# Attention maxima through one transpose and GpSimd, and the first W1 chunk turned during the third layer norm

## What was changed

In the heads both maxima tiles become one tile, zeroed beforehand, in which the first 128 queries' four columns and the second 128 queries' four columns stand 32 columns apart; one transpose turns 36 columns. ScalarE copies the two groups of four rows with the shift into a small row tile `mrow`, and GpSimd spreads it over the four heads, between its rounded copies and its subtractions of the rope weights. ScalarE does its part ahead of the last exponential of the step. VectorE takes the first head's maxima one step earlier, and the maxima of W1's rows at another place. After Wo, TensorE turns all eight tiles of W1's first chunk during the layer norm (before: two before it, two behind the masked rows, four in the first product step), ScalarE copies them from PSUM to SBUF, and VectorE rounds them from there. The ring buffer of the third chunk is then loaded in one piece, and scaled in four whole rows rather than eight halves; one row of the second chunk is scaled by GpSimd. The second chunk's turns come two steps earlier.

```diff
-            nmax = [sb(ml, f"nmax{i}", [P, QT, GROUP]) for i in range(2)]
+            nmax = [rows_of_b1[:, 64 * i:64 * (i + 1)].rearrange("p (t h) -> p t h", t=QT) for i in range(2)]
...
-            def split_w(pool, g):
+            def split_w(pool, g, between=None):
                 landed(pool, g % 2, USE_ROPE + g // 2)
                 h, l, r = wh[g % 2], wl[g % 2], rope_raw(g % 2)
                 for i in range(2):
                     pool.tensor_copy(half_of(h, i), half_of(r, i)).then_inc(w_hi, 1)
+                if between is not None:
+                    between()
                 for i in range(2):
...
@@ turn_max
                         if g:
-                            pe.wait_ge(m_row, g)
-                        for t in range(QT):
-                            last = pe.transpose(bank[2][0:GROUP, t * P:(t + 1) * P], nmax[g % 2][:, t, :], ident[:, :])
-                        last.then_inc(nt_ready, 1)
+                            pe.wait_ge(m_small, g * QT)
+                        both = rows_of_b1[:, 64 * (g % 2):64 * (g % 2) + 32 + GROUP]
+                        pe.transpose(bank[2][0:32 + GROUP, 0:P], both, ident[:, :]).then_inc(nt_ready, 1)
...
@@ max_rows
                         act.wait_ge(nt_ready, g + 1)
-                        act.activation(qmix[g % QBUF][96:100, :, :],
-                                       bank[2][0:GROUP, 0:T].unsqueeze(1).to_broadcast([GROUP, GROUP, T]), ACT.Copy,
-                                       bias=SHIFT / RSQRT).then_inc(m_row, 1)
+                        if g:
+                            act.wait_ge(m_row, g)
+                        for t in range(QT):
+                            act.activation(mrow[96:100, t * P:(t + 1) * P], bank[2][32 * t:32 * t + GROUP, 0:P],
+                                           ACT.Copy, bias=SHIFT / RSQRT).then_inc(m_small, 1)
...
@@ heads_scalar
-                        if g == NG - 2:
-                            max_rows(g + 1)
+                        max_rows(g + 1)
                         exps(g, 3)
                         high_p(g, 3)
                         if g == NG - 2:
                             high_wo(5)
-                        else:
-                            max_rows(g + 1)
...
@@ heads_vector
+                    link(dve.memset(rows_of_b1[:, :], 0.0))
                     for g in range(FIRST, NG):
-                        maxima(g + 1, 0)
                         maxima(g + 1, 1)
+                        if g % 2 == 0 and g >= 0 and LATE + g // 2 < NF:
+                            maximum_w1(LATE + g // 2)
...
-                        low_p(g, 2)
                         if valid(g - 1):
                             stage_outputs(dve, g - 1)
+                        low_p(g, 2)
...
+                        maxima(g + 2, 0)
                         low_p(g, 3)
-                        if g % 2 == 1 and LATE + (g + 1) // 2 < NF:
-                            maximum_w1(LATE + (g + 1) // 2)
...
@@ heads_gpsimd
+                    def spread_max(g):
...
+                        pool.wait_ge(m_small, (g + 1) * QT)
...
+                        pool.tensor_copy(qmix[g % QBUF][96:100, :, :],
+                                         mrow[96:100, :].unsqueeze(1).to_broadcast([GROUP, GROUP, T])).then_inc(m_row, 1)
+                        pool.wait_ge(m_row, g + 1)
...
-                            split_w(pool, g + 3)
+                            split_w(pool, g + 3, lambda: spread_max(g))
+                        else:
+                            spread_max(g)
...
-            FIRST_BANK = (0, 1, 0, 1, 2, 3, 2, 3)
+            FIRST_BANK = (4, 5, 0, 1, 2, 0, 1, 2)
+            w1_turned_rows = hT[:, 2 * KT:4 * KT, :].rearrange("p (k a) q -> p k (a q)", a=2)
...
-            SCALE_AT_FIRST = ((), (0,), (1,), (2, 3), (), (), (), ())
+            SCALE_AT_FIRST = ((), (2,), (3,), (), (), (), (), ())
...
-                    sp.wait_ge(hb_ready, KT // 2)
-                    sp.dma_start(raw(0)[:, :, 0:HALF], w1_t[2][:, :, 0:HALF]).then_inc(w1_left, 16)
                     sp.wait_ge(hb_ready, KT)
-                    load(sp, 0, raw(0)[:, :, HALF:], w1_t[2][:, :, HALF:])
+                    load(sp, 0, raw(0), w1_t[2])
...
@@ first_turn
-                        if k in (2, 3):
-                            pe.wait_ge(b_ready, 4 + k - 1)
+                        if k == 2:
+                            pe.wait_ge(x2_done, 2)
                         elif k == 4:
-                            pe.wait_ge(q1_b, 2)
-                        elif k == 5:
-                            pe.wait_ge(q1_lo, 4)
-                        elif k in (6, 7):
-                            pe.wait_ge(b_ready, 4 + k - 1)
+                            pe.wait_ge(x2_done, 3)
+                        elif k >= 5:
+                            pe.wait_ge(w1_out, k - 2)
...
                     def w1_turned():
                         pe.wait_ge(t_ready, CH)
-                        pe.wait_ge(x2_done, QT)
-                        for k in range(2):
+                        for k in range(4):
                             first_turn(k)
-                        keep_warm(pe, 4, 8)
+                        keep_warm(pe, 6, 2)
+                        for k in (4, 5):
+                            first_turn(k)
+                        keep_warm(pe, 6, 2)
+                        pe.wait_ge(w1_out, 2)
                     def between_rows():
                         pe.wait_ge(x2_done, 2 * QT)
-                        keep_warm(pe, 2, 6)
+                        keep_warm(pe, 3, 2)
+                        for k in (6, 7):
+                            first_turn(k)
+                        keep_warm(pe, 3, 3)
                     def masked_rows():
+                        pe.wait_ge(w1_out, KT)
                         keep_warm(pe, 2, 10)
...
-                            first_turn(2 + h)
+                            if h == 0:
+                                keep_warm(pe, 2, 2)
...
-                    SECOND_TURNS = ((), (), (), (0,), (1, 2), (3, 4), (5,), (6,))
+                    SECOND_TURNS = ((), (0,), (1,), (2,), (3,), (4,), (5,), (6,))
                     def first_step():
-                        first_turn(4)
...
-                            if k in (1, 2, 3):
-                                first_turn(k + 4)
-                            if k == 3:
+                            if k == 1:
                                 pe.wait_ge(t_ready, 2 * CH)
...
@@ scalar engine, behind the heads
+                    def turned_out(k):
+                        act.wait_ge(hb_ready, k + 1)
+                        act.activation(w1_turned_rows[:, k, :], bank[FIRST_BANK[k]][:, :], ACT.Copy).then_inc(w1_out, 1)
+                    for k in (0, 1):
+                        turned_out(k)
                     layernorm_root(act, 2, 0)
+                    turned_out(2)
                     for h in range(2):
                         y_row_act(act, 2, 0, h, onat)
+                    for k in (3, 4):
+                        turned_out(k)
+                    layernorm_root(act, 2, 1)
+                    turned_out(5)
+                    y_row_act(act, 2, 1, 1, onat)
+                    for k in (6, 7):
+                        turned_out(k)
                     landed(act, 1, USE_W1)
-                    scale_w1(act, 1, 0)
-                    layernorm_root(act, 2, 1)
-                    y_row_act(act, 2, 1, 1, onat)
...
@@ GpSimd, behind the heads
+                    pool.tensor_scalar(raw(1)[:, 0, :], raw(1)[:, 0, :], rw1[:, CH:CH + 1], None, ALU.mult).then_inc(t_ready, 1)
...
@@ first_rounded
-                        dve.wait_ge(hb_ready, k + 1)
+                        dve.wait_ge(w1_out, k + 1)
...
-                        dve.tensor_scalar(rnd[k % 4][:, :], bank[FIRST_BANK[k]][:, :], m, m, ALU.add, ALU.subtract).then_inc(b_ready, 1)
+                        dve.tensor_scalar(rnd[k % 4][:, :], w1_turned_rows[:, k, :], m, m, ALU.add, ALU.subtract).then_inc(b_ready, 1)
```

More of the change, by code:

```diff
@@ L96, in build @@
         bqc, bkc, b2c = (sb(top, n, [P, KT]) for n in ("bqc", "bkc", "b2c"))
-        b1rows = sb(top, "b1rows", [NF, P])
+        rows_of_b1 = sb(top, "rows_of_b1", [P, P])
+        b1rows = rows_of_b1[0:NF, :]
         b1c = sb(top, "b1c", [P, NF])
@@ L247, in build @@
             wk_hi, wk_dve, wk_pool = sem("wk_hi"), sem("wk_dve"), sem("wk_pool")
-            qbk_ready, b1_ready, a_misc, bk_split = sem("qbk_ready"), sem("b1_ready"), sem("a_misc"), sem("bk_split")
+            bias_ready, a_misc, bk_split = sem("bias_ready"), sem("a_misc"), sem("bk_split")
             YT = KT // 2
@@ L349, in first_turns @@
                         pe.wait_ge(tb_lo, 8)
-                        pe.transpose(bank[7][:, 0:NF], b1rows[:, :], ident[0:NF, 0:NF]).then_inc(b1_ready, 1)
+                        pe.transpose(bank[7][:, 0:NF], b1rows[:, :], ident[0:NF, 0:NF]).then_inc(bias_ready, 1)
                         landed(pe, 1, USE_WQ)
```

(72 more changed lines are left out.)

## The computation

```python
x = x + xattn(layernorm(x), ctx_4096, ...)            # x: 1 x 256 x 1024
# latent attention, 128 heads: 8 content and 64 rope dimensions each
c_q, c_kv = x @ Wq_down, x @ Wkv_down
q_c = (c_q @ Wq_up).reshape(b, s, 128, 8)
q_r = (x @ Wq_rope).reshape(b, s, 128, 64)
k_c, v_c = ...                                         # from c_kv
k_r = x @ Wk_rope                                      # one for all heads
scores = (einsum('bqhd,bkhd->bhqk', q_c, k_c) + einsum('bqhd,bkd->bhqk', q_r, k_r)) / sqrt(72)
out = einsum('bhqk,bkhd->bqhd', softmax(scores), v_c)  # then @ Wo
# feed forward, W1: 4096 x 1024, W2: 1024 x 4096
def ste_quant_rows(a):
    scale = max(max(abs(a), axis=-1) / 127, 1e-8)
    return clip(round(a / scale), -127, 127) * scale
def linear8bit(x, W, b):
    outlier = max(abs(x), over rows) > 3.0             # by column
    x_in, x_out = where(outlier, 0, x), where(outlier, x, 0)
    return ste_quant_rows(x_in) @ ste_quant_rows(W).T + x_out @ W.T + b
x = x + linear8bit(linear8bit(layernorm(x), W1, b1), W2, b2)
```

## Where the time went without the edit

| | |
|---|---|
| median of three runs | 914.42 us |
| the profiled execution | 915.0 us, span 913.1 us |
| TensorE busy | 893.2 us, 98% of the span |
| VectorE, ScalarE, GpSimd busy | 684.3, 629.5, 487.4 us (75%, 69%, 53%) |
| chain that ended last | TensorE 84%, VectorE 6%, ScalarE 4%, DMA 3% |
| heads, 329 to 604 us, busy | TensorE 274.8, VectorE 235.6, ScalarE 238.2, GpSimd 210.5 of 275.0 us |
| third layer norm, 640 to 657 us, busy | TensorE 15.2, VectorE 15.7, ScalarE 11.9, GpSimd 2.6 of 17.0 us |
| start of W1, 657 to 675 us, busy | TensorE 16.8, VectorE 15.5, ScalarE 13.8, GpSimd 12.8 of 18.0 us |

### Its profile

How to read it: one execution, slowest core, us unless ns; L and a number is a source line. 1 busy time by engine, 2 the same in 40 slices (tenths; PEclk the granted TensorE clock), 3 DMA queues, 4 the chain that set the end, 5 groups by cost and what they waited for, 6 DMA issues and landing times.

```text
span 913.1 us, 19073 instructions
## 1 busy us (share of the span) xinstructions
PE 893.2 (98%) x6877; PEld 819.2 (90%) x6877; DVE 684.3 (75%) x1090; ACT 629.5 (69%) x1097; POOL 487.4 (53%) x330
## 2 busy tenths in 40 slices
PE   8999999999999999999999999999999999999997
PEld 7998888888887899999999999987789999899997
DVE  6457676668546578888888888986978888887754
ACT  5524434575435678888888889886678787887862
POOL 0220000135344897686877868773276667376663
PEclk9999999999999999999999999999999999999999
DMA  8565775777754898656556565556143343224221
GB/s 334 211 240 193 294 276 226 285 274 307 273 190 122 228 314 249 207 185 187 181 180 211 183 187 178 181 189 228 50 139 137 140 164 113 93 94 183 93 93 47
DMA packets 80792, 174.83 MB, mean 191 GB/s; under 512 B 7728, under 2 KB 57680, under 8 KB 78160
## 3 DMA queue, kind: packets, MB, share of 16 engines
q1 hardware_dynamic: 80016, 173.63, 55.1%
q10 hardware_dynamic: 704, 0.23, 0.1%
HBM read 161.51 MB, written 11.53 MB: 190 GB/s over the span
## 4 chain that ended last, share of the span: by engine, by line
PE 84%; DVE 6%; ACT 4%; DMA 3%; issue 2%; SPq 0%; DVEq 0%; POOL 0%; ACTq 0%
PE bank L51 21%; PE bank L53 20%; PE bank L52 20%; PE bank L1427 3%; PE bank L1456 3%; PE bank L1457 3%; PE bank L579 3%; PE bank L1861 2%; PE bank L2148 2%; PE bank L1472 2%; DMA ring<-in_L_xattn_Wq_dram 1%; PE bank L1439 1%; PE bank L337 1%; DVE runmax L2439 1%; PE bank L1107 1%
## 5 line engine op out<-in xcount | busy, mean ns | idle before, releaser
L1038 POOL TENSOR_TENSOR wl<-ring,wh 128x1024 fp32r<-128x1024 f32 x68 | 162.1, 2410 | 0.0
L51 PE MATMUL bank<-act_all,W_all 128*128 128x256 f32 (+1 forms) x512 | 153.6, 300 | 1.4 <-POOL W_all L2389 1.0
L51 PE MATMUL bank<-act_all,wh 128*128 128x256 f32 x512 | 146.0, 285 | 0.8 <-DVE qq L1667 0.8
L52 PE MATMUL bank<-act_all,wh 128*128 128x256 f32 x512 | 144.1, 281 | 0.0
L53 PE MATMUL bank<-act_all,wl 128*128 128x256 f32 x512 | 143.6, 281 | 0.0
L53 PE MATMUL bank<-act_all,W_all 128*128 128x256 f32 (+1 forms) x512 | 143.6, 280 | 0.0
L543 POOL TENSOR_TENSOR xa_WT_l<-ring,xa_WT_h 128x1024 fp32r<-128x1024 f32 x16 | 43.7, 2750 | 172.9 <-ACT xa_WT_h L538 163.1
L2389 POOL TENSOR_TENSOR W_all<-rnd,W_all 128x512 fp32r<-128x512 f32 x72 | 92.3, 1293 | 56.5 <-ACT W_all L2274 51.3
L1674 DVE TENSOR_TENSOR pl<-bank,ph 128x512 f16<-128x512 f32 x128 | 88.1, 688 | 42.2 <-ACT ph L1603 38.0
L1035 POOL CAST wh<-ring 128x1024 fp32r<-128x1024 f32 x68 | 69.2, 1047 | 66.9 <-PE bank L53 64.7
L51 PEld LDWEIGHTS bank<-act_all,W_all 128*128 128x128 f32 x512 | 96.6, 189 | 2.6 <-POOL W_all L2389 1.6
(11 more groups left out here) (279 smaller groups left out, 2605.9 us busy)
## 6 DMA issues: line engine op xcount, KB each, us to landing
ring<-in_ctx_dram SPq DMA_DIRECT2D x16, 2048.0 KB, 7.8
ring<-in_L_attn_Wq_rope_dram SPq DMA_DIRECT2D x32, 1024.0 KB, 6.5
ring<-in_L_ffn_W_dram SPq DMA_DIRECT2D x14, 2048.0 KB, 7.6
panel<-in_L_ffn_W_dram SPq DMA_DIRECT2D x48, 512.0 KB, 4.2
w1p<-in_L_ffn_W_dram SPq DMA_DIRECT2D x16, 512.0 KB, 4.2
ring<-in_L_xattn_Wq_dram SPq DMA_DIRECT2D x2, 2048.0 KB, 11.8
ring<-in_L_xattn_Wk_dram SPq DMA_DIRECT2D x2, 2048.0 KB, 7.8
ring<-in_L_attn_Wo_dram SPq DMA_DIRECT2D x4, 1024.0 KB, 5.6
```

The costliest lines, as they stand in the source:

```text
L51: pe.matmul(out, lh, rh, start=start, stop=False, skip_group_check=True)
L52: pe.matmul(out, lh, rl, start=False, stop=False, skip_group_check=True)
L1038: pool.tensor_tensor(half_of(l, i), half_of(r, i), f32(half_of(h, i)), ALU.subtract).then_inc(w_lo, 1)
```

## A guess before measuring

TensorE was taken to bound the heads, a VectorE and ScalarE chain the layer norm behind Wo. Savings of 2.2 us in the heads and 2.0 us behind Wo made 4.2 us: 910.2 us, range 908.2 to 912.4.

## Measured

New time over old: 1.010, so slower.

The kernel became slower. Its median is 923.73 us (921.49 to 926.43, six runs) against 914.45 us (913.39 to 915.12, six runs) for the kernel before on the same chip: ratio 1.010, interval 1.008 to 1.012. The forecast was 910.2 us.

A forecast was written before the change was run, and what follows sets the result against it.

The forecast's parts named there:

- no new wait there: Heads, GpSimd's spread and later subtractions: about half a microsecond left before the second scores, subtractions in time, no added wait.
- TensorE follows without a wait, and every other engine has room: Heads: TensorE sets the time, its instructions following one another without a wait; only what leaves TensorE counts.
- The spread costs about a cast; the subtractions come 1 to 2.4 us later, still in time; no new wait there: Heads, GpSimd: spread as long as a 1.0 us cast, before second scores; subtractions end before the next step's weights are wanted.
- One transpose fewer saves 0.07 us in each group, 2.2 us: Heads, TensorE: two maxima transposes take 0.14 us; dropping one saves about 0.07 us in each of 32 groups, 2.2 us.
- Turns in the layer norm and no wait for the third chunk, 2.0 us: Behind Wo: moved turns save 1.3 and 0.3 us, a vanished wait 1.24 us; less GpSimd and ScalarE delays, 2.0 us.
- The way to slower: Heads: GpSimd's spread costs 2.4 us, second scores wait about 0.9 us in each of 32 groups, near 939 us; slower 0.06.

The follow-up runs named there:

- The W1 part alone: The kernel before with only the change's W1 hunks and none of the heads: 914.93 us, ratio 0.9997 against the kernel before.

## Review

### Why the prediction was wrong

**The outcome's main cause.** The kernel became 9.3 us slower (914.45 to 923.73 us), since the spread of the maxima on GpSimd brought two new waits of TensorE into the heads. The step of the prediction that failed is "no new wait there": it put the spread and the later subtractions at nothing. The larger loss is a collision in steps 26 to 30 of the 32, which took 52.20 us against 47.00. GpSimd now spreads between its casts and its subtractions, so these start 4.37 us after the casts do (441.26 to 445.63 in a middle step) and not 1.98 us (442.83 to 444.81). In four of the last steps they then overlap VectorE's low part of the attention output, which takes 2.1 to 2.6 us, where it took 1.0 to 1.5 before the change and takes 0.43 alone. That instruction stands ahead of the low part of the attention weights, for which TensorE waits 3.9 us in six waits; behind the longest of them the granted clock was 0.58 (626 to 629 us). With the last six groups spread by ScalarE instead, VectorE's instruction took 0.41 to 0.63 us in these four steps, so it is the spread that brings the two together. Moving only this VectorE instruction to where GpSimd idles took the kernel from 923.73 to 916.31 us, 7.4 us, and the five steps from 52.20 to 46.34 us. On top of the other repair below it took 919.71 to 913.27 us, 6.4 us. The five steps are then 0.66 us shorter than before the change, so the repair gives back somewhat more than the change had cost there.

**The second cause** is the first step of the heads. There GpSimd's spread stands in its program behind four subtractions that are done once (4.53 us) and two casts; TensorE waits 3.24 us and then runs some 6 us at 1.2 GHz. Spreading the first two groups by ScalarE again took the kernel from 923.73 to 919.71 us, and with the low part moved from 916.31 to 913.27 us, so 4.0 and 3.0 us. The step itself went from 15.04 to 8.68 us in the trace. Two things that take from these 6.4 us are seen: the next step is 0.7 us longer with this repair (10.71 us), and in the trace with both repairs TensorE waits 2.3 us for a load in the first step, which takes 12.73 us there. How often that wait comes, and what the rest is, is not settled.

**"TensorE follows without a wait, and every other engine has room": half right.** It was read from one step in the middle, and it held there: the step took 9.46 us, against 9.48 before. It did not hold in the first step, where GpSimd has extra work, nor in the last ones, where VectorE has; only the steps between group 2 and group 26 are alike.

**"The spread costs about a cast; the subtractions come 1 to 2.4 us later, still in time; no new wait there": the sizes were right, the conclusion failed.** The price was right (1.04 us), and so was the margin (0.65 us ahead of the second scores; forecast about half a microsecond). The lateness was right too. Its consequence was judged only by who reads the subtractions' results, not by what runs beside them: VectorE's low part of the attention output took 2.63 us beside a subtraction of 2.40 us that began 0.05 us earlier, against 0.43 us in GpSimd's gap. The Trainium skill, "SBUF — State Buffer", states in "Who interferes with whom" that a VectorE instruction with two SBUF inputs contends with a GpSimd instruction that reads SBUF, and in "SBUF: two separate sides" that the one that starts first keeps the shared ports for its whole length while the other is blocked. By that rule, an estimate for the pair is 2.40 + 0.43 us less the 0.05 us of head start, 2.78 us; the trace, with 2.63 us, agrees roughly. Another pair does not agree: a one-column VectorE instruction with two SBUF inputs, 0.16 us otherwise, began 0.10 us behind a GpSimd scaling of 2.85 us and took 1.03 us, where the rule gives an estimate of 2.91 us. There the measurement decides.

**"One transpose fewer saves 0.07 us in each group, 2.2 us": wrong in size.** The turn of the maxima did get cheaper, by 0.10 us to the next start, but the step only by 0.017 us (9.480 to 9.463), 0.4 us over 24 steps, and about half of that lies in two steps behind the disturbed start. By the rows a loop through three engines binds: second scores at 446.20, exponentials, low parts of the weights, then VectorE's low part of the queries at 451.27, whose first two of four instructions end near 452.15 (an estimate from their common 1.78 us), and with that the next rope product at 452.29. That product starts 0.20 us behind its predecessor, where it was 0.12 us before; the saved time came back as this delay. No run took the loop apart, so it is read from the trace and not shown by an experiment. With both faults mended the whole kernel is 1.4 us faster than before (913.27 against 914.64 us), a ratio of 0.9984 (0.9974 to 0.9993).

**"Turns in the layer norm and no wait for the third chunk, 2.0 us": the wait went, the gain hardly showed.** The W1 part alone measured 914.93 us against 914.85 us, 0.9997 (0.9987 to 1.0007), so a gain of 2.0 us, 0.22%, lies outside the interval. The wait of 1.24 us did vanish. The traces gain 1.5 us (change as a whole) and 1.75 us (alone) between the first addition to x behind Wo and the last; over seven kernels with this part they gain 0.30 to 2.43 us, the least in three that wait 1.1 to 1.2 us for a chunk of the second matrix. Waits for GpSimd's low parts rose from 1.0 to 1.7 us, and a one-column VectorE instruction of the layer norm took 1.03 us rather than 0.16 beside GpSimd's new row scaling. Why the gain of the trace is not in the medians stays open; in the profiled run of the W1 part alone the stretch ahead of it was 1.6 us longer, with a wait of 1.70 us for a load that the edit does not touch.

**The way to slower** that was named, a spread of 2.4 us in every group (939 us), did not come; what came was a delay of the instructions behind the spread, and its place in the first step. A range of 908.2 to 912.4 us had no room for a wait of this size, since it was built on savings alone.

### What to carry to other kernels

Work given to an engine with idle time delays everything behind it in that engine's program: ask not only who needs those later results, but what they will now run beside, as here a VectorE instruction with two SBUF operands. Look at the first and the last rounds of a loop by themselves, with the one-off work that stands in each engine's program there; a middle round, as here, may say nothing of them. And price a wait of TensorE by the step that contains it, as the wait alone (3.24 us) was about half of what it cost (6.10 us).

### What the runs showed of the hardware

- A VectorE subtraction of 128x256 takes 0.43 us alone and 2.63 us beside a GpSimd subtraction of 128x1024 that began 0.05 us ahead of it (2.40 us). A one-column VectorE instruction took 1.03 us, 0.16 otherwise, beside a GpSimd scaling of 2.85 us, begun 0.10 us ahead: it was held, but not to the other's end.
- After an idle time of 3.24 us TensorE was granted half its clock for some 6 us (330 to 336 us): 21 matmuls in the last 4 us of it, against 34 in the 4 us that followed.
- One transpose of 36 columns cost 0.04 us to the next start where two of 4 columns cost 0.14.
- A copy of 4x1024 on GpSimd took 1.04 us, as long as one of its casts of 128x1024 (2.02 us for two): with 4 partitions or 128, the time was the same.
